# Attention scores of two units issued together ahead of the dense and value products

### What does this kernel compute?

```python
h = tok(x)                            # convolution over 32 taps, @ Wv.T, @ Wo.T
n = layernorm(h)
q, k, v = heads(n @ wq + bq), heads(n @ wk + bk), heads(n @ wv + bv)
scores = where(causal, q @ k.T / 4.0, -inf)
h = h + (softmax(scores) @ v) @ wo + bo
h = h + ffn(layernorm(h))             # 2 shared experts, and 2 of 16 routed ones
```

### What was edited?

TensorE's loop over units is changed; no other engine's list is. Before, the products assigned to unit n follow its scores. After, the scores and masks of units n and n+1 go first, then the products of n, then those of n+1.

```diff
+                def products(st, n):
+                    g, u = divmod(n, UNITS)
+                    if n in (1, 2) and st.front:
+                        hid_rows(st, n - 1)
+                    if u == 4:
+                        ...products_with_values, 3 times...
+                    if n == 5 and st.attend:
+                        max_T(st, 1, 0)
+                    if n == 6 and st.maxima:
+                        values(st, 0)
+                    if n in (8, 9) and st.front:
+                        normed_T(st, n - 8)
+                    if n in (13, 14) and st.front:
+                        query_key(st, "q", n - 13, w_q)
+                    if n in (17, 18) and st.front:
+                        query_key(st, "k", n - 17, w_k)
+                    if n == 20 and st.maxima:
+                        max_T(st, 0, 1)
+                    if n in (22, 23) and st.finish:
+                        out_rows_(st, n - 22)
+                    if n in (24, 25) and st.mix:
+                        conv(st, n - 24)
+                    if n == 27 and st.maxima:
+                        values(st, 1)
+
                 def step(st):
-                    for n in range(GROUPS * UNITS):
-                        g, u = divmod(n, UNITS)
-                        scores(st, g, u)
-                        ...the same products, inline...
+                    for n in range(0, GROUPS * UNITS, 2):
+                        scores(st, *divmod(n, UNITS))
+                        scores(st, *divmod(n + 1, UNITS))
+                        products(st, n)
+                        products(st, n + 1)
                 run_steps(eng, step)
```

More of the change, by code:

```diff
@@ L649, in products_with_values @@
                         last.then_inc(pv_done, 1)
-                def step(st):
-                    for n in range(GROUPS * UNITS):
-                        g, u = divmod(n, UNITS)
-                        scores(st, g, u)
[L655 to L680, removed]
@@ new lines, in products @@
+                def products(st, n):
[3 more added lines that the diff above has]
+                    if u == 4:
+                        for t in range(NT):
+                            if g == 0 and st.finish:
+                                products_with_values(st, 3, -1, t)
+                            if g > 0 and st.attend:
+                                products_with_values(st, g - 1, 0, t)
+                    if n == 5 and st.attend:
[16 more added lines that the diff above has]
+                        values(st, 1)
```

### What does the profiler show before the change?

The page is one execution under the profiler, slowest core; times in us unless marked ns, Lnnn a source line. Parts: engine busy times, 40 slices in busy tenths (PEclk is TensorE's granted clock), DMA queues, the critical chain, the costliest instruction groups (busy, mean ns, idle before and its releaser), DMA issues. The chain is left out here.

```text
span 2078.5 us, 49087 instructions
## 1 busy us (share of the span) xinstructions
PE 1862.9 (90%) x14417; PEld 1378.9 (66%) x14418; DVE 1390.6 (67%) x3805; ACT 977.6 (47%) x2062; POOL 956.8 (46%) x1315
## 2 busy tenths in 40 slices
PE   4799999999999999999999999848999996988883
PEld 4677777777777777777777776435666664887783
DVE  3367777778778778788788787336677674255554
ACT  1146556656656556556556555412233330444441
POOL 4024344344344444444444444414666664166676
PEclk7589999999999999999999999758999998999997
DMA  2233334334334334334334333152332322799997
GB/s 67 65 103 128 126 123 130 120 125 134 116 125 138 112 125 138 112 124 137 114 122 137 117 107 131 64 139 82 103 111 103 109 92 70 225 322 325 325 327 225
DMA packets 214514, 291.08 MB, mean 140 GB/s; under 512 B 44854, under 2 KB 176666, under 8 KB 214426
## 3 DMA queue, kind: packets, MB, share of 16 engines
q1 hardware_dynamic: 168634, 183.07, 28.4%
q10 hardware_dynamic: 27744, 57.68, 7.4%
q0 software_dynamic: 18048, 49.31, 7.3%
HBM read 83.25 MB, written 129.69 MB: 102 GB/s over the span
## 5 line engine op out<-in xcount | busy, mean ns | idle before, releaser
L797 DVE TENSOR_REDUCE neg_max<-bank 120x1 f32<-120x376 f32 (+2 forms) x896 | 526.9, 597 | 258.6 <-PE bank L589 248.5
L722 ACT ACTIVATE probs<-bank 128x376 f32<-128x376 f32 (+2 forms) x896 | 454.2, 522 | 302.6 <-PE bank L607 296.8
L575 PE MATMUL bank<-k_rows,q_rows 64*128 64x128 f32 (+2 forms) x1536 | 429.2, 352 | 49.2 <-DVE neg_max L797 25.3
L607 PE MATMUL bank<-q_rows,k_rows 64*120 64x120 f32 (+2 forms) x1536 | 394.2, 341 | 3.0 <-ACT probs L722 2.8
L575 PEld LDWEIGHTS bank<-k_rows,q_rows 64*128 64x128 f32 (+1 forms) x1536 | 239.2, 188 | 205.6 <-DVE neg_max L797 66.5
L916 POOL TENSOR_SCALAR_AFFINE_SELECT probs<-probs 128x512 f32<-128x512 f32 (+1 forms) x384 | 233.2, 626 | 285.8 <-ACT probs L722 285.8
L589 PE MATMUL bank<-causal,own_row 64*120 64x120 bf16 (+4 forms) x1792 | 278.4, 236 | 0.0
L1719 POOL DMA_INDIRECT x_sorted<-r_normed,route x188 | 183.3, 975 | 131.4 <-DVE route L1570 79.1
L2069 POOL DMA_INDIRECT y_got<-y_sorted,p_route x188 | 181.9, 968 | 122.6 <-issue 119.2
L607 PEld LDWEIGHTS bank<-q_rows,k_rows 64*128 64x128 f32 (+1 forms) x1536 | 224.5, 186 | 8.8 <-ACT probs L722 5.3
L589 PEld LDWEIGHTS bank<-causal,own_row 64*128 64x128 bf16 (+2 forms) x1792 | 179.8, 117 | 28.5
(11 more groups left out here) (204 smaller groups left out, 3803.5 us busy)
## 6 DMA issues: line engine op xcount, KB each, us to landing
x_sorted<-zeros ACTq DMA_DIRECT2D x32, 816.0 KB, 3.9
y_sorted<-zeros ACTq DMA_DIRECT2D x32, 816.0 KB, 4.5
x_rows<-x_sorted SPq DMA_DIRECT2D x51, 512.0 KB, 6.4
y_sorted<-p_y_rows SPq DMA_DIRECT2D x51, 512.0 KB
q_rows<-q_flat_hi SPq DMA_DIRECT2D x256, 94.0 KB
k_rows<-k_flat_hi SPq DMA_DIRECT2D x256, 94.0 KB
q_rows<-q_flat_lo SPq DMA_DIRECT2D x128, 94.0 KB
k_rows<-k_flat_lo SPq DMA_DIRECT2D x128, 94.0 KB
```

Of the source, the lines that this page charges most:

```text
L575: eng.matmul(ps[0:T[t], m * w:(m + 1) * w], q[rows, slot, t * P:t * P + T[t]], k[rows, slot, 0:w], start=(m == 0), stop=False, skip_group_ ...
L607: last = eng.matmul(ps[0:T[t], m * w:(m + 1) * w], k[64 * c:64 * c + 64, slot, t * P:t * P + T[t]], q[64 * c:64 * c + 64, slot, t * P:S], ...
L722: eng.activation(probs[g % 2][0:T[t], first:first + len(heads), OFF[t]:OFF[t] + w], bank_exp[n % 2][0:T[t], 0:len(heads) * w].rearrange("k ...
L797: eng.tensor_reduce(dst, src, AX.X, ALU.max, negate=True).then_inc(max_taken, 1)
```

### What were the times without the change?

| what | us |
|---|---|
| median of 3 runs | 2087.22 |
| lowest and highest | 2080.22, 2510.79 |
| the profiled execution's own time | 2080.18 |
| its span in the trace | 2078.5 |
| TensorE products busy | 1862.9 (90%) |
| VectorE busy | 1390.6 (67%) |
| ScalarE busy | 977.6 (47%) |

### What was predicted before the run?

TensorE's instruction stream was taken as the limit. Four new pairs at 0.17 us save 0.68 us a step, 22 us over 32 batches, other effects cancelling; from 2087 us it forecast 2063 us, range 2036 to 2090.

### What happened to the run time?

Slower: a run takes 2.8% more time than it did.

The changed kernel takes 2142.65 us (median of 10 runs, 2135.31 to 2149.64) against 2088.0 us for the kernel before on the same chip: a ratio of 1.028, 95% interval 1.0254 to 1.0304, so 2.8% slower. The ratio compares the means of the fast runs, without the one run of 2510.79 us of the kernel before. The profiled spans are 2147.3 and 2078.5 us, 68.8 us apart.

A forecast was written before the change was run, and what follows sets the result against it.

The forecast's parts named there:

- TensorE's stream is the limit: Attention stage: TensorE busy 193.8 of 200 us, so only shortening its instruction stream or the 6 us idle can show.
- Each new pair saves 0.17 us: Units back to back on TensorE: two take 0.77 us, a lone one 0.47; four new pairs save 0.68 us a step.
- Waits for the banks change little: Scores' waits for VectorE and ScalarE, 65 us in 600, mostly hidden; real idle about 1.2 us a step, expected little changed.
- the lumps cancel: Two units reaching VectorE and ScalarE at once, and dense outputs later and in lumps, were expected to cancel; no size given.
- The granted clock of 1.00: TensorE in the attention stage: clock read from the trace before the change; the forecast had no term for a fall.
- The strongest way to the other side: Lumps make VectorE or ScalarE read banks late; TensorE waits 1.2 us more each step, about 2103 us; no separate chance.

### Why was the prediction wrong?

The forecast was 2063 us, within 2036 to 2090; measured were 2142.65 us, a ratio of 1.028. (The sum of the prediction, 22 us off 2087, gives 2065 us; the other 2 us of its forecast stand in no term of it.) The main cause of the slowdown is that only TensorE's list was paired. ScalarE still reads the dense bank of an even unit before it takes the exponentials of the next one. As that product now follows the next unit's scores, finished scores wait behind an unfinished product, and TensorE waits for their bank two units on. With ScalarE's list paired in the same way, and nothing else changed, the kernel took 2048.89 us, 1.7% faster than before. The loss has two parts, waits and a low clock.

- **TensorE's stream is the limit.** Right. Idle and stretched TensorE time account for the whole: 2.12 us in each of 32 steps is 67.8 us, the spans are 68.8 us apart.
- **Each new pair saves 0.17 us, 0.68 us in a step, 22 us in all.** The mechanism was right, the size too small. With ScalarE's list matched, TensorE's busy time in a step fell from 37.64 to 36.44 us, by 1.20 us, or 38 us in 32 steps. What the other 0.5 us is was not isolated. The two units whose length gave the 0.17 us show only how the second starts beneath the masks of the first; a new pair also spares TensorE one change from products back to scores, which is not in that figure and was not measured. And two of the ten neighbours of the kernel before had a wait between them (0.35 and 0.26 us), so they stood together in the list but not in time.
- **Waits for the banks change little, the lumps cancel.** This is the step that failed. It counted waits and reasoned on buffers, but did not lay TensorE's new order beside ScalarE's list, entry by entry. For VectorE it was right: VectorE reads the product of unit n after the maxima of unit n+1, so it already had the order that fits, and with ScalarE's list matched the waits for it were 36.8 us in 600, near the 39.1 before. (In the changed kernel they were 15.6 us; there TensorE more often waited for ScalarE.) ScalarE reads it before the exponentials of unit n+1, and the waits for it rose from 25.8 to 56.8 us. Idle time went from 1.14 to 2.54 us in a step, 1.40 us more, 45 us in 32 steps. The Trainium skill, "PSUM — Partial Sum Buffer", section "Engine vs sequencer instructions", says that "ScalarE/VectorE/GpSimdE queues are strict FIFO". The trace agrees: ScalarE stood idle for 2.44 us before a read while the scores of its next entry were finished.
- **The granted clock of 1.00 was taken as given.** It fell to a mean of 0.97 over 600 us, in stretches of 3.4 or 6.8 us at the lower of the two levels; they begin at or just after TensorE's late start of unit 23, in about nine of fifteen steps. Twelve output products took 5.48 us in one of them, 2.86 us in a step of the same kernel without one, and 1.99 and 1.12 us before the change. The steps without such a stretch took 39.64 us in the mean, all steps 40.89 us. So the low clock is worth 1.25 us in a step, 40 us in all, somewhat less than the new waits. With only ScalarE's read of the maxima of unit 20 moved behind the exponentials of unit 21, and TensorE's list as changed, the wait before unit 23 was gone, the clock was 1.00 and the step 39.03 us: 1.25 us shorter by the clock, 0.39 by idle time, and the rest by busy time. That run took 2084.54 us, ratio 1.000 (0.9982 to 1.0024). The Trainium skill, "TensorE: Matmul & The Clock Gate", section "A second HAM failure mode: psum-queue depth-cycling", tells of another kernel in which short idle times between groups of products made the clock swing between its levels. The trace agrees: the clock fell again and again between 600 and 1200 us, and no idle time of TensorE there was over 0.7 us.
- **The strongest way to the other side: readers late by lumps, 1.2 us more waiting in a step, 2103 us.** The kind of loss was named, for both readers alike, and its size was near the 1.40 us measured. What was missing is the clock: with the waits but a mean clock of 1.00, as when only the five pairs that ScalarE reads were joined, the kernel took 2103.19 us, a ratio of 1.008.

The sum by the runs, for a step: waits +1.40, low clock +1.25, pairs -0.54 (the busy time of 37.10 us in the steps at full clock, less the 37.64 us before) make 2.11 us, and 2.12 were measured. With the waits gone the pairs gave 1.20 us; it seems that a pair with a wait in it saves less.

Three things stay open. The steps of the changed kernel that kept the full clock had the same waits as those that lost it (2.6 and 2.5 us of idle time in two successive ones), so the three waits are not all that decides it. With the wait before unit 23 absent, in the kernel that joined only the five pairs that ScalarE reads, one stretch at the lower clock came all the same, against 19 in the changed kernel. And it was not tried whether removing the wait before unit 21, with that before 23 kept, would restore the clock as well.

### What carries over to other kernels?

When one engine's program order is regrouped, write beside it the lists of every engine that reads its results and ask at each entry whether finished work now stands behind unfinished work; regroup the readers in the same change, since neither list pays alone (TensorE alone 1.028, ScalarE alone 1.051, both 0.983). A queue that has slack on average (ScalarE busy for 118 of 200 us) still stops the limiting engine by its order. And a TensorE close to its limit at full clock has the clock itself to lose: price a new short wait with the stretch at half clock that may follow it (here 1.6 us for one of 3.4 us, about 3 us for one of 6.8 us).

### What did the runs show of the hardware that was not expected?

The granted clock fell to its lower level although TensorE never stood idle for more than about 0.7 us at a time and was busy for 94% of the stretch. Nor does the idle time of a step decide it alone: of two successive steps of the changed kernel, one with 2.5 us of idle time had 6.8 us at the lower level and one with 2.6 us had none. What the changed kernel had more of than the kernels that kept the clock was a third wait, 0.45 us, soon after two others of 0.57 and 0.64 us. Removing that one, on TensorE's side or on ScalarE's, took the stretches at the lower level between 150 and 1250 us from 19 to none in both cases.
